# The gated sum of a decoder's last stage: the layernorm's row as a scale of x and a 73rd row of the up-projection

**Trace summary.** How to read it: one execution, slowest core, us unless ns; L and a number is a source line. 1 busy time by engine, 2 the same in 40 slices (tenths; PEclk the granted TensorE clock), 3 DMA queues, 4 the chain that set the end, 5 groups by cost and what they waited for, 6 DMA issues and landing times.

```text
span 2647.9 us, 38004 instructions
## 1 busy us (share of the span) xinstructions
PE 2396.1 (90%) x14411; PEld 1175.2 (44%) x14411; DVE 1848.5 (70%) x3423; ACT 816.2 (31%) x1629; POOL 711.5 (27%) x981
## 2 busy tenths in 40 slices
PE   4888888799989999899898999979988999988996
PEld 2334343454444444454453444444444444435444
DVE  5677887657957776756876767775695777765576
ACT  2454333322123333321213333331221333342110
POOL 3332443124212222213411222222430222221220
PEclk9999999899999999899998999989998999999997
DMA  7687778856547777866745777686663677776543
GB/s 213 162 213 172 174 183 181 206 142 145 126 101 146 144 143 145 187 150 147 151 104 118 142 149 144 131 205 156 147 131 94 136 146 145 143 162 171 112 80 96
DMA packets 983130, 393.49 MB, mean 149 GB/s; under 512 B 936796, under 2 KB 946012, under 8 KB 982948
## 3 DMA queue, kind: packets, MB, share of 16 engines
q1 hardware_dynamic: 980356, 381.63, 66.3%
q10 hardware_dynamic: 2592, 9.44, 1.1%
HBM read 122.56 MB, written 33.55 MB: 59 GB/s over the span
## 4 chain that ended last, share of the span: by engine, by line
PE 59%; DVE 20%; DMA 8%; issue 7%; ACT 3%; POOL 3%; SPq 1%; ACTq 0%; POOLq 0%; DVEq 0%
PE ps_p L563 8%; PE ps_p L565 8%; PE ps_p L564 8%; DMA r<-pn 7%; PE ps_s L563 7%; PE ps_s L565 7%; PE ps_s L564 7%; PE ps_s L623 6%; PE ps_o L650 5%; DVE pn L884 5%; DVE peak L924 2%; ACT probs L802 2%; DVE bn L889 2%; PE ps_s L628 1%; POOL pn L1174 1%
## 5 line engine op out<-in xcount | busy, mean ns | idle before, releaser
L1174 POOL TENSOR_SCALAR pn<-probs,rden 128x640 f16<-128x640 f32 (+7 forms) x512 | 396.4, 787 | 1260.0 <-DVE rden L936 763.0
L802 ACT ACTIVATE probs<-ps_s,low,sizes 128x640 f32<-128x640 f32 (+7 forms) x512 | 421.2, 826 | 865.0 <-DVE low L927 752.9
L884 DVE SCALAR_TENSOR_TENSOR pn<-probs,rden,pn 128x640 f16<-128x640 f32 (+7 forms) x512 | 461.3, 937 | 153.4 <-POOL pn L1174 151.9
L563 PE MATMUL ps_p<-r,w 128*128 128x512 f16 x1344 | 516.4, 384 | 3.5 <-DVE qk L884 3.5
L564 PE MATMUL ps_p<-r,w 128*128 128x512 f16 x1344 | 515.5, 384 | 0.0
L565 PE MATMUL ps_p<-r,w 128*128 128x512 f16 x1344 | 515.0, 383 | 0.0
L623 PE MATMUL ps_s<-qk 64*128 64x512 f16 (+3 forms) x2304 | 245.7, 340 | 122.9 <-ACT probs L802 112.3
L924 DVE TENSOR_REDUCE peak<-ps_s 128x2 f32<-128x1280 f32 (+3 forms) x128 | 241.6, 1887 | 93.6 <-PE ps_s L628 91.0
L650 PE MATMUL ps_o<-r,vn 128*64 128x512 f16 (+3 forms) x2304 | 210.4, 339 | 31.4 <-issue 31.1
L623 PEld LDWEIGHTS ps_s<-qk 64*128 64x128 f16 x2304 | 92.0, 97 | 272.0 <-ACT probs L802 147.2
L565 PEld LDWEIGHTS ps_p<-r,w 128*128 128x128 f16 x1344 | 132.9, 99 | 162.9 <-issue 7.8
(11 more groups left out here) (189 smaller groups left out, 3546.2 us busy)
## 6 DMA issues: line engine op xcount, KB each, us to landing
w<-w_pairs SPq DMA_DIRECT2D x72, 512.0 KB, 4.0
r<-wo_pairs SPq DMA_DIRECT2D x16, 1024.0 KB, 6.6
w_raw<-in_x SPq DMA_DIRECT2D x32, 512.0 KB, 4.2
out<-r SPq DMA_DIRECT2D x32, 512.0 KB, 2.9
w_pairs<-w SPq DMA_DIRECT2D x24, 512.0 KB, 7.1
qk<-in_x SPq DMA_DIRECT2D x24, 512.0 KB, 4.5
w_raw<-in_ctx_t SPq DMA_DIRECT2D x16, 512.0 KB, 5.0
w_raw<-in_w_qkv ACTq DMA_DIRECT2D x12, 512.0 KB, 6.3
```

The costliest lines, as they stand in the source:

```text
L563: pe.matmul(ps, lh, rh, start=start and k == ks[0], stop=False)
L802: act.activation(probs_part(q, j, w), ps_s[:, j, scores(q)], ACT.Exp, bias=low[:, n % 2, i:i + 1], scale=sc(n), accum_out=den[:, n % 2, i: ...
L884: dve.scalar_tensor_tensor(out=to, in0=bank, scalar=scale, in1=rounded, op0=ALU.mult, op1=ALU.subtract).then_inc(ok, 1)
L1174: pool.tensor_scalar(to, src, scale, 1.0, ALU.mult, ALU.mult).then_inc(ok, 1)
```

**Starting point.**

| what | value |
|---|---|
| time, median of 3 runs (lowest to highest) | 2648.34 us (2646.84 to 2651.65) |
| the profiled execution's own time; its span | 2649.84 us; 2647.9 us |
| TensorE busy | 2396.1 us, 90% of the span |
| VectorE busy | 1848.5 us, 70% |
| ScalarE busy | 816.2 us, 31% |
| GpSimd busy | 711.5 us, 27% |
| chain that ended last, by engine | TensorE 59%, VectorE 20%, DMA 8%, issue 7%, ScalarE 3%, GpSimd 3% |
| L1066, the addition of the scaled normalised row, 32 times | 1277 ns at least, median 1279, 2087 at most |
| L1166, the last addition, 32 times | 1208 ns at least, median 1210, 1226 at most |

**Reference program.**

```python
x = x + ffn(layernorm(x), ...)
# ffn of a normalised row x:
gate = sigmoid(imp_slope * (score - imp_center))   # 8 experts
sel_scale = gate.max(axis=1)[..., None]            # s
sel_idx = gate.argmax(axis=1)
mod_x = einsum(lora_update[sel_idx], x - debias_w[sel_idx])          # 8 numbers
mod_x_bias = bias_w[sel_idx] + einsum(lora_degen[sel_idx], mod_x)
return (1.0 - sel_scale) * x + sel_scale * mod_x_bias
```

**Patch.** With g = (1 - s)/1024, rs and sh the layernorm's scale and shift of a token (times 1024), the sum x1 + g * norm3 + up is written as x1 * (1 + g * rs) + (up + g * sh). The product g * sh becomes a 73rd number beside the 72 gated ones, and meets a row of ones in the up-projection. The factor goes into Y, which becomes a scalar_tensor_tensor. The 1024-wide instruction at the end of GB goes; two instructions of one column stand ahead of the gating product. TX waits for the split of the block three earlier (d_lo) in place of f_x. Once at the start two memsets prepare the 73rd row.

```diff
+GR = GK + 1
...
-        up_hi = sb(es, "up_hi", [GK, DM], F32R)
+        up_hi = sb(es, "up_hi", [GR, DM], F32R)
...
-                        pe.transpose(ps_o[0:GK, 1, 0:P], low_h[:, i % 2, :], ident[:, :]).then_inc(l_turn, 1)
+                        pe.transpose(ps_o[0:GR, 1, 0:P], low_h[:, i % 2, :], ident[:, :]).then_inc(l_turn, 1)
...
                         if i >= 3:
-                            act.wait_ge(f_x, T - 2)
+                            act.wait_ge(d_lo, T - 2)
...
-                    dve.tensor_copy(up_hi[:, :], up_raw[:, :]).then_inc(set_split, 1)
+                    dve.memset(up_hi[EXPERTS * LOW:GR, :].bitcast(F32), 1.0)
+                    dve.memset(up_lo[EXPERTS * LOW:GR, :].bitcast(F32), 0.0).then_inc(set_split, 1)
                     dve.wait_ge(set_split, 1)
-                    dve.tensor_tensor(up_lo[:, :], up_raw[:, :], up_hi[:, :].bitcast(F32), ALU.subtract)
+                    dve.tensor_copy(up_hi[0:GK, :], up_raw[:, :]).then_inc(set_split, 1)
+                    dve.wait_ge(set_split, 2)
+                    dve.tensor_tensor(up_lo[0:GK, :], up_raw[:, :], up_hi[0:GK, :].bitcast(F32), ALU.subtract)
...
                     dve.tensor_scalar(low_h[:, i % 2, 64:GK], g8[:, 8, :], g1[:, 3:4], g1[:, 2:3], ALU.is_equal,
                                       ALU.mult).then_inc(f_w, 1)
+                    dve.tensor_scalar(low_h[:, i % 2, GK:GR], sh3[:, i:i + 1], g1[:, 4:5], None, ALU.mult)
+                    dve.tensor_scalar(ve3[:, i:i + 1], rs3[:, i:i + 1], g1[:, 4:5], 1.0, ALU.mult,
+                                      ALU.add).then_inc(f_x, 1)
                     dve.wait_ge(f_w, T + 1)
                     lh = low_h[:, i % 2, 0:64].rearrange("p (n h) -> p n h", h=LOW)
                     dve.tensor_tensor(lh, lh, low_h[:, i % 2, 64:GK].unsqueeze(2).broadcast_to([P, EXPERTS, LOW]),
                                       ALU.mult).then_inc(f_g, 1)
-                    dve.scalar_tensor_tensor(out=x1[:, i, :], in0=norm3(i), scalar=g1[:, 4:5], in1=x1[:, i, :],
-                                             op0=ALU.mult, op1=ALU.add).then_inc(f_x, 1)
...
                     elif kind == "Y":
                         dve.wait_ge(u_mm, T + 1)
                         dve.wait_ge(f_x, T + 1)
-                        dve.tensor_tensor(x1[:, i, :], ps_p[:, :, :].rearrange("p h d -> p (h d)"), x1[:, i, :],
-                                          ALU.add).then_inc(y_ok, 1)
+                        dve.scalar_tensor_tensor(out=x1[:, i, :], in0=x1[:, i, :], scalar=ve3[:, i:i + 1],
+                                                 in1=ps_p[:, :, :].rearrange("p h d -> p (h d)"), op0=ALU.mult,
+                                                 op1=ALU.add).then_inc(y_ok, 1)
```

More of the change, by code:

```diff
@@ L166, in decoder_layer @@
         ffn16 = sb(es, "ffn16", [P, 2, KC, FW], F16)
-        up_hi = sb(es, "up_hi", [GK, DM], F32R)
-        up_lo = sb(es, "up_lo", [GK, DM], F32R)
+        up_hi = sb(es, "up_hi", [GR, DM], F32R)
+        up_lo = sb(es, "up_lo", [GR, DM], F32R)
         ffn_c = sb(es, "ffn_c", [P, FW])
@@ L226, in decoder_layer @@
             g1 = sb(s1, "g1", [P, 8])
-            low_h = sb(s1, "low_h", [P, 2, GK])
-            lt_hi = sb(s1, "lt_hi", [GK, P], F32R)
-            lt_lo = sb(s1, "lt_lo", [GK, P], F32R)
+            low_h = sb(s1, "low_h", [P, 2, GR])
+            lt_hi = sb(s1, "lt_hi", [GR, P], F32R)
+            lt_lo = sb(s1, "lt_lo", [GR, P], F32R)
         w_raw = sb(es, "w_raw", [P, 2, KC * P])
@@ L876, in rest @@
                             act.wait_ge(u_mm, T)
-                        act.activation(lt_hi[:, :], ps_o[0:GK, 1, 0:P], ACT.Copy).then_inc(lt_ok, 1)
+                        act.activation(lt_hi[:, :], ps_o[0:GR, 1, 0:P], ACT.Copy).then_inc(lt_ok, 1)
                 walk("ACT", attend, rest)
@@ L1160, in rest @@
                         dve.wait_ge(lt_ok, T + 1)
-                        dve.tensor_tensor(lt_lo[:, :], ps_o[0:GK, 1, 0:P], lt_hi[:, :].bitcast(F32),
+                        dve.tensor_tensor(lt_lo[:, :], ps_o[0:GR, 1, 0:P], lt_hi[:, :].bitcast(F32),
                                           ALU.subtract).then_inc(ll_ok, 1)
```

**Outcome.** The kernel needs nearly the same time, 0.32% less.

The changed kernel took 2645.6 us, median of 20 runs (2639.61 to 2651.38), beside 2653.53 us (2646.84 to 2659.21) for 20 runs of the kernel before. The ratio is 0.9968, with a 95% interval of 0.9959 to 0.9976: 0.32% or 8.5 us faster, between 6.4 and 10.9 us. The kernel before came out 5.2 us above the median of its first three runs; the ratio compares the 20 with the 20.

What follows compares the result with a forecast made beforehand. The chain of waits through VectorE was taken to bound the tails' first part, TensorE the rest. 8 x (2.0 - 0.35) = 13, less 1 and 1, is 11 us, so 2637 us, range 2631 to 2644 us.

Steps and rivals of the forecast that it cites:

- Where the change acts: In the tails' first 70 us, where the next batch's normalisation shares VectorE and GpSimd with the gate; batch 3 excluded.
- 8 x (2.0 - 0.35) = 13: Main gain in the tails: eight removed instructions at 2.0 us, less 0.35 us a block for added ones: 13 us.
- 0.35 us for the two small instructions that were added: Ahead of the gating product: two one-column instructions, each about 0.2 us, partly in a wait's shadow, about 0.35 us a block.
- a side case worth 0.9 us a block: The removed instruction's wait only moves to the next instruction; each removal is worth 0.9 us, time about 2643 us.
- The count of eight: Removed instructions on the chain of waits in the tails' first part: eight, including the unread start of that stretch.
- The two costs: Two memsets at the start, about 1 us; the added instructions in the kernel's last three blocks, 1 us.
- the last addition keeps its size: The addition's new form, with scale and PSUM operand, takes 1.15 to 1.24 us on the chain, as before (1.21).

**Why the prediction had the place right and the price wrong.**

The main cause: removing the VectorE instruction shortens a block by what such an instruction takes undisturbed, 1.14 us from its start to the next one's, and not by the 2.01 us that it showed on the chain of waits. The rest of the 2.01 us was a wait for a GpSimd pass and moved to the next VectorE instruction with two SBUF inputs, the lower half of the split ahead of the cross-attention, which grew from 1.21 to 2.05 us. In each of three tails four blocks, the stretch from the third to the seventh addition of the cross-attention, became 4.0 to 4.4 us shorter together. With the instruction put back alone the four blocks took 60.3 us again (batches 1 and 2), against 55.7 us in the changed kernel and 60.1 us before. With it twice in the kernel before they took 64.7 us, 1.15 us a block more, although the added one shows 2.05 us. And with one GpSimd pass a block done by ScalarE, before and after, the change took 4.38 us from the four blocks, as it does otherwise (4.37 us).

Where the change acts was forecast rightly: in the part of a tail in which VectorE also normalises the next batch's rows, and not behind it, where TensorE is busy 72 of 75 us, nor in the last batch, whose blocks take 50.3 us before and after.

The step that failed is the price in "8 x (2.0 - 0.35) = 13": each removed instruction was counted at the 2.0 us that it shows, less 0.35 us for the two small instructions that were added. Both terms were mis-sized. The removal is worth 1.14 us. The prediction named that price, that the wait moves on, as a side case worth 0.9 us a block; the traces show that it is what happens. The two added instructions cost nothing in the blocks where GpSimd's passes hold VectorE up, because the wait behind them ends at the same time; in the other blocks they cost 0.11 us, as from the instruction ahead of them to the gating product it is 0.44 us instead of 0.33 us.

The count of eight held. The chain of waits of the kernel before has the removed instruction eight times at 2.01 us, twice in the first tail and three times in the next two. Twelve blocks get shorter, four a tail, by 4.04, 4.37 and 4.37 us, 12.8 us together; but the next step is 1.9, 1.2 and 1.2 us longer, because TensorE, busy without a gap from its last wait for the gate on, sets its end. Two, three and three removed instructions lie ahead of that last wait. So 8.4 us are left, where 13 were forecast: 1.05 us for each of the eight. The count came from the chain alone; that the blocks which it leaves out get shorter too and give it back to TensorE was not in the forecast.

The two costs came out near their size, one of them partly by luck. The memsets that prepare the 73rd row move the first pair by 1.1 us (1 was forecast). The last tail, from its eighth cross-attention addition to the kernel's last addition, is 0.94 us longer (1 was forecast, as three blocks of 0.35). Only 0.5 of the 0.94 us is the change's work: three blocks of 0.11 us for the gate and 0.06 us for the last addition. Most of the rest lies in one block: it took 9.42 us at a granted clock of 0.50 (the level of 1.2 GHz) in the changed kernel and 8.92 us at 0.69 in the kernel before, and in the 8 us ahead of it TensorE had been busy 2.9 us in both. With the GpSimd pass done by ScalarE in both kernels, the last tail is only 0.33 us longer with the change. That the last addition keeps its size was slightly wrong: its new form takes 1.27 us, not 1.21. The addition that it was priced by has a constant scale; one with its scale in a column, as the new form has it, stood in the kernel before and took 1.28 us.

The time of 2645.6 us lies 1.6 us above the range of 2631 to 2644 us. Two things make that: the gain of 8.5 us (6.4 to 10.9) where 11 were forecast, and a kernel before that measured 2653.5 us beside it, 5.2 us above the three runs on which the range was built. With 11 us from 2653.5 the time would have been 2642.5; with 8.5 from 2648.3 it would have been 2640. So the smaller gain alone would have stayed inside.

What stays open is the sum of a single profile. Its tails and the two costs give 8.4 less 2.0, 6.4 us, and the profiled span only 1.8 us. In batch 0 of the kernel before the last part of the tail was 1.7 us shorter than after; in its last 11 us TensorE's granted clock was 0.95, and in batches 1 and 2 before and in batches 0 to 2 after 0.74 to 0.77 (full speed is 2.4 GHz, the lower level 1.2 GHz). From the eighth cross-attention addition on, TensorE had been busy 94% of the time in either case (44.3 of 47.3 us in batch 0, 46.0 of 48.7 us in batch 1 before). Windows of 11 us that end 0.2 to 0.6 us behind the start of the tail's last addition (the columns are us, busy time of PE, PEld, DVE, ACT and POOL, granted clock, DMA share and GB/s), in the tails of batches 0 and 1 before:

```profile
753.80:764.80 11.00, 8.24 (x47) 4.29 (x45) 2.26 (x4) 0.76 (x2) 0.00 (x0) 0.95 0.30 78
1389.60:1400.60 11.00, 7.67 (x37) 4.27 (x34) 2.69 (x4) 0.76 (x2) 0.00 (x0) 0.76 0.41 96
```

and in the same two after:

```profile
754.50:765.50 11.00, 8.16 (x39) 4.56 (x37) 2.35 (x4) 0.76 (x2) 0.00 (x0) 0.76 0.40 95
1386.40:1397.40 11.00, 8.11 (x39) 4.51 (x37) 2.39 (x4) 0.76 (x2) 0.00 (x0) 0.74 0.40 95
```

So 1.7 of the 4.6 us by which the two sums differ go with the clock in that one tail; the remainder falls into the attention between the tails, which the change does not touch: from the last addition of the second tail to the third cross-attention addition of the next it is 514.7 us before and 517.5 us after, 2.8 us more. No run tells what that was. The effect on the mean is the ratio of the 20 runs.

**What to carry to other kernels.**

Where VectorE instructions with two inputs in SBUF stand beside passes of GpSimd, price a removed one at its undisturbed time, not at the duration that the trace shows: ask which instruction will then take the wait. Here, in the blocks where the two overlap, the number of long VectorE instructions was the number of GpSimd's passes (three, or two with one pass taken off), so taking a pass off GpSimd (0.84 us a block) and taking an instruction off VectorE (1.1 us) are two separate gains that add: the ratio is 0.9969 (0.9956 to 0.9982) and 0.9968 (0.9959 to 0.9976) alone, 0.9935 (0.9913 to 0.9956) together. And a gain in a stretch that one engine sets ends where the next engine takes over: count the removed instructions up to the last wait of that next engine (here eight, while twelve blocks got shorter), and look at the step behind it.

**What the runs showed of the hardware.**

GpSimd and VectorE took turns instruction by instruction. The VectorE instruction that meets a GpSimd pass of 1.04 us is long by 0.84 us (2.05 against 1.21), and the pass that meets a VectorE instruction is long too (2.01 against 1.04 us). Which VectorE instruction it is does not matter: with one removed, added or put back, in the blocks where GpSimd's passes run beside the gate the long ones are always the first two of 1024 columns behind the 64-column gating product, and the first alone where GpSimd has one pass fewer.

The Trainium skill, page "SBUF — State Buffer", section "Who interferes with whom", says that a VectorE instruction with two SBUF inputs contends with a GpSimd instruction that reads SBUF, that one with at most one SBUF input, outside the two-port performance modes, does not, and that the port pair which the two share is an exclusive lock. The traces agree: beside the same GpSimd pass the two added one-column instructions take 0.21 and 0.20 us, as in the last tail (0.21 and 0.20 us), while the 64-column product behind them, with two SBUF inputs, takes 0.88 us and ends 0.08 us behind the pass, against 0.22 us in the last tail, where no such pass runs beside it.

Two small ones. A scalar_tensor_tensor of 1024 columns that nothing disturbs takes 1.27 to 1.28 us with its scale in a column, with a PSUM operand first, second or none at all, and 1.22 us with a constant scale and a PSUM operand first. A memset of 9 rows of 1024 float32 takes 0.91 us.
